# Splat attention in strips, its row maxima as three bf16 pieces, and differential attention finished on GpSimd

**Trace summary.** The page is one execution under the profiler, slowest core; times in us unless marked ns, Lnnn a source line. Parts: engine busy times, 40 slices in busy tenths (PEclk is TensorE's granted clock), DMA queues, the critical chain, the costliest instruction groups (busy, mean ns, idle before and its releaser), DMA issues. The chain is left out here.

```text
span 3965.5 us, 58977 instructions
## 1 busy us (share of the span) xinstructions
PE 3487.0 (88%) x21108; PEld 2113.7 (53%) x21108; DVE 2082.8 (53%) x5917; ACT 1319.3 (33%) x3253; POOL 433.8 (11%) x996
## 2 busy tenths in 40 slices
PE   8989899995799998557777777899997999899998
PEld 5656566663566655344545544444444665544444
DVE  4444444554465653478779796333334654433343
ACT  2333232330254444039576684100000444200000
POOL 0000000001111111006142343000001000000000
PEclk9999999996699997579899998999998999899999
DMA  2111111110000000010000001121210000111211
GB/s 67 48 36 48 37 46 38 45 38 6 13 2 2 2 2 1 6 40 2 2 2 1 2 2 52 14 43 31 45 18 14 2 1 10 51 27 31 45 30 31
DMA packets 34787, 92.37 MB, mean 23 GB/s; under 512 B 6244, under 2 KB 11492, under 8 KB 31976
## 3 DMA queue, kind: packets, MB, share of 16 engines
q1 hardware_dynamic: 31464, 80.69, 8.5%
q0 software_dynamic: 3072, 8.39, 0.7%
HBM read 69.93 MB, written 2.10 MB: 18 GB/s over the span
## 5 line engine op out<-in xcount | busy, mean ns | idle before, releaser
L1890 DVE CUSTOM_DVE_ANT_0 differential_added<-bank,differential_mask 128x384 f32<-128x384 f32 (+3 forms) x512 | 229.8, 488 | 162.8 <-PE bank L1703 157.6
L1703 PE MATMUL bank<-differential_k_strip,differential_q_strip 32*128 32x128 f32 (+3 forms) x1024 | 276.7, 519 | 23.8 <-DVE differential_q_rows L1890 23.0
L1116 ACT ACTIVATE splat_probs<-bank,splat_neg_max 128x128 f32<-128x128 f32 (+3 forms) x512 | 270.2, 543 | 42.9 <-DVE splat_neg_max L1310 40.7
L2342 ACT ACTIVATE moe_silu<-bank 128x512 f32<-128x512 f32 x64 | 38.2, 597 | 738.9 <-PE bank L2237 738.9
L696 DVE COPY big_pT<-bank 128x128 f32<-128x128 f32 (+3 forms) x256 | 125.7, 491 | 290.1 <-PE bank L546 288.9
L1725 PE MATMUL bank<-differential_q_strip,differential_k_strip 32*128 32x512 f32 (+3 forms) x1024 | 278.0, 498 | 0.0
L1792 ACT ACTIVATE differential_pT<-bank 128x512 f32<-128x512 f32 (+1 forms) x384 | 186.8, 525 | 220.6 <-PE bank L1725 219.9
L523 PE MATMUL bank<-x_normed_T,big_w 128*128 128x512 f32 x512 | 251.6, 616 | 0.0
L639 ACT ACTIVATE big_probs<-bank,big_neg_max 128x128 f32<-128x128 f32 (+3 forms) x256 | 134.3, 527 | 336.3 <-DVE big_neg_max L683 336.3
L1310 DVE TENSOR_REDUCE splat_neg_max<-bank 128x1 f32<-128x128 f32 (+3 forms) x512 | 226.3, 484 | 36.1 <-PE bank L1005 35.4
L2230 PE MATMUL bank<-moe_xeT,moe_w 128*128 128x512 f32 x512 | 236.9, 606 | 0.0
(11 more groups left out here) (364 smaller groups left out, 7403.3 us busy)
## 6 DMA issues: line engine op xcount, KB each, us to landing
big_w<-in_big_w SPq DMA_DIRECT2D x64, 449.0 KB, 3.2
moe_w<-in_moe_w SPq DMA_DIRECT2D x16, 1248.0 KB, 5.7
moe_rep<-moe_softT SPq DMA_DIRECT2D x128, 128.0 KB
big_wo<-in_big_wo POOLq DMA_DIRECT2D x64, 128.0 KB, 2.3
moe_sw<-in_moe_shared SPq DMA_DIRECT2D x2, 1088.0 KB, 5.8
x_resid<-in_x SPq DMA_DIRECT2D x1, 2048.0 KB, 8.4
out<-x_resid SPq DMA_DIRECT2D x1, 2048.0 KB, 7.5
splat_pT<-in_splat_pos SPq DMA_DIRECT2D x1, 1024.0 KB, 6.0
```

The lines of the kernel that those rows point to most:

```text
L1116: nc.scalar.activation(probs[m][:, n % (LAG + 1), 0:width], c.bank[:, 2 * m + n % DEEP, 0:width], ACT.Exp, bias=neg_max[m][:, n:n + 1], ac ...
L1703: last = nc.tensor.matmul(c.bank[:, S_BANKS[lane % len(S_BANKS)], at:at + (i + 1) * P], q_strip[rows, s % 2, i * P:(i + 1) * P], k_strip[m ...
L1890: last = nc.vector.tensor_tensor_reduce(added[:, lane % len(S_BANKS), at:at + width], bank[:, at:at + width], mask[:, T - width:T], 1.0, - ...
```

**Timings so far.**

- Time, median of 3 runs: 3976.28 us (3970.42 to 3986.61)
- Profiled execution: 3967.24 us, span 3965.5 us
- Granted TensorE clock, mean: 0.928 of full speed
- TensorE matmul busy: 3487.0 us (88%)
- VectorE busy: 2082.8 us (53%)
- ScalarE busy: 1319.3 us (33%)
- GpSimd busy: 433.8 us (11%)

**Reference program.**

```python
def differential(x):                       # 32 score maps of 8 channels, two to a head
    probs = softmax(q @ k.T / sqrt(8) + causal).reshape(B, H, 2, T, T)
    attn = (probs[:, :, 0] - lam * probs[:, :, 1]) @ v
    attn = attn * rsqrt(mean(attn * attn, -1) + 1e-6) * g_subln * (1 - LAMBDA_INIT)
    return attn @ Wo + bo

def splat(x):
    scores = q @ k.T / sqrt(16)
    std_out = out_proj(softmax(where(mask, scores, neg)))
    gauss(u) = exp(-0.5 * sum((u - pos) ** 2) / scales ** 2)     # 8 splats to a head
    dirp(u) = tanh((u - pos) @ dirn)
    splat_attn = (amp * gauss(q)) @ gauss(k).T + strength * (amp * gauss(q) * dirp(q)) @ (gauss(k) * dirp(k)).T
    gsa_out = out_proj(softmax(where(mask, scores + sensitivity * splat_attn, neg)))
    return (1 - blend) * std_out + blend * gsa_out
```

**Change tried.** Splat attention moves to `build_strips`: its heads have 16 channels of q or k and 16 of features in one strip; the first map's score matmul reads the first 16 rows, the second map's all 32. There is no free channel for the maximum, so `split_tops` cuts the two maxima of a row into three bf16 pieces each, and a bf16 matmul subtracts them in PSUM. ScalarE drains and squares q and k; features are made by VectorE for the first batch and by GpSimd for the others. In differential attention the addition of the two maps and the normalisation of a group go from VectorE to GpSimd. The zero fills of q rows (and, in rope, of k rows) cover only the padding.

```diff
-    MOMENTS, NORMED, FIRST_T, PROJECT = (-44, -42, -38, -34) if not two else (-60, -57, -52, -48)
+    MOMENTS, NORMED, FIRST_T, PROJECT = {"rope": (-44, -42, -38, -34), "differential": (-60, -57, -52, -48),
+                                         "splat": (-92, -89, -84, -80)}[kind]
+    ARGUED, BENT = -64, -40
...
+        if kind == "splat":
+            made = (("q", QH), ("k", KH), ("qf", D), ("kf", D), ("v", VH))
...
-            plan.append((first - 9, "q strip", b, g))
-            plan += [(first - 7 + 2 * i, f"k strip {i}", b, g) for i in range(maps)]
-            plan.append((first + span + 4, "q2 strip", b, g))
+            plan += [(first - 3 - 2 * (len(strips) - i), f"{what} strip", b, g) for i, what in enumerate(strips)]
+            plan.append((first + span + 4, f"{topped} top strip", b, g))
...
+                queries = top_strip[:, s % 2, :]
+                if kind == "splat":
+                    for i, at in KEY_LANES[lane_kind]:
+                        nc.tensor.matmul(bank[:, at:at + T - i * P], minus[rows, m, :], queries[rows, i * P:T],
+                                         start=False, stop=False, skip_group_check=True)
+                    queries = strip["q"][:, s % 3, :]
+                keys = strip["k2" if m and kind == "differential" else "k"][:, s % 3, :]
+                rows = strip_rows(j, m)
...
+            def split_tops(s):
+
+                place = lambda piece: top_rows[:, s % 2, :, :, :].rearrange("p t h (m d) -> p t h m d", m=2)[:, :, :, :, piece]
+                left = tops_left[:, :, :, :]
+                after(dve, max_ready, (s + 1) * span)
+                link(nc.vector.tensor_copy(place(0), tops[:, s % 2]))
+                link(nc.vector.tensor_tensor(left, tops[:, s % 2], place(0), ALU.subtract))
+                link(nc.vector.tensor_copy(place(1), left))
+                link(nc.vector.tensor_tensor(left, left, place(1), ALU.subtract))
+                nc.vector.tensor_copy(place(2), left).then_inc(split_ready.sem, 1)
...
+        def arguments(eng, ops, link, b):
+
+            per_splat = lambda a: a.rearrange("p (a n) -> p a n", a=1).broadcast_to([P, 2 * NT, H1 * 8])
+            by_tile = lambda a: a[:, :, :, :, :].rearrange("p s t h n -> p (s t) (h n)")
+            wait_drained(eng, "kf", b, 1)
+            link(ops.tensor_tensor(by_tile(gauss), by_tile(gauss), per_splat(half_p2[:, :]), ALU.subtract))
+            link(ops.tensor_tensor(by_tile(tilt), by_tile(tilt), per_splat(p_dir[:, :]), ALU.subtract))
+            ops.tensor_tensor(by_tile(gauss), by_tile(gauss), per_splat(held["logs"][:, 0, :]), ALU.mult)
+            ops.tensor_tensor(by_tile(tilt), by_tile(tilt), per_splat(inv_norm[:, :]), ALU.mult).then_inc(args_ready.sem, 1)
...
+            def combine(s):
+
+                b, g = divmod(s, NG)
+                out = attn[:, b % 2, :, g * HG * DH1:(g + 1) * HG * DH1].rearrange("p t (h d) -> p t h d", d=DH1)
+                wait_drained(pool, "rows", b, g * maps + 1)
+                last = nc.gpsimd.tensor_tensor(out, out, second[:, :, :, :], ALU.add)
+                last.then_inc(combined.sem, 1)
+
+            def scale_outputs(s):
+
+                b, g = divmod(s, NG)
+                out = attn[:, b % 2, :, g * HG * DH1:(g + 1) * HG * DH1].rearrange("p t (h d) -> p t h d", d=DH1)
+                by_tile = lambda a: a[:, :, :].rearrange("p (t h) d -> p t h d", t=NT)
+                after(pool, combined, s + 1)
+                nc.gpsimd.tensor_tensor(by_tile(square), out, out, ALU.mult).then_inc(square_ready.sem, 1)
+                link(nc.gpsimd.tensor_tensor(out, out, by_tile(gain), ALU.mult))
+                after(pool, sums_of_squares, s + 1)
+                link(nc.gpsimd.tensor_scalar(mean_sq[:, :], mean_sq[:, :], 1.0 / DH1, RMS_EPS, ALU.mult, ALU.add))
+                link(nc.gpsimd.tensor_tensor(rms[:, :], mean_sq[:, :], halves[:, :], ALU.pow))
+                scale = rms[:, :].rearrange("p (t h a) -> p t h a", t=NT, a=1).broadcast_to([P, NT, HG, DH1])
+                nc.gpsimd.tensor_tensor(out, out, scale, ALU.mult).then_inc(group_done.sem, 1)
...
-            nc.gpsimd.memset(q_rows[:, :, :, :, :], 0.0).then_inc(zeroed.sem, 1)
-            nc.gpsimd.memset(k_rows[:, :, :, :], 0.0).then_inc(zeroed.sem, 1)
+            if kind == "differential":
+                nc.gpsimd.memset(q_rows[:, :, :, :, :].rearrange("p b t h (m d) -> p (b t h) m d", m=2)[:, :, :, dk:], 0.0)\
+                  .then_inc(zeroed.sem, 1)
+                nc.gpsimd.memset(k_rows[:, :, :, :], 0.0).then_inc(zeroed.sem, 1)
+            elif kind == "rope":
+                nc.gpsimd.memset(q_rows[:, :, :, :, DH1:], 0.0).then_inc(zeroed.sem, 1)
+                nc.gpsimd.memset(k_rows[:, :, :, :].rearrange("p b t (h d) -> p (b t h) d", d=STRIP)[:, :, DH1:], 0.0)\
+                  .then_inc(zeroed.sem, 1)
...
-            elif stage in ('rope', 'differential'):
+            elif stage in ('rope', 'differential', 'splat'):
                 build_strips(c, stage, ins)
```

More of the change, by code:

```diff
@@ L1535, in owner @@
     def owner(what):
-        if what in ("q", "k", "rows", "y") or what == "v" and kind == "differential":
+        if what in ("q", "k"):
+            return "scalar" if kind == "splat" else "vector"
+        if what in ("qf", "kf", "rows", "y") or what == "v" and kind == "differential":
             return "vector"
@@ L1572, in build_strips @@
         sb = lambda name, shape, dt=F32: c.sb(f"{kind}_{name}", shape, dt, ctx=ctx)
-        held = {n: sb(n, list(ins[f"{kind}_{n}"].shape)) for n in loads}
-        STEP = DH1 if two else 0
+        held = {n: sb(n, list(ins[f"{kind}_{n}"].shape)) for n in loads if n not in ("pos", "dir", "wq_out", "wk_out")}
+        STEP = DH1 if kind == "differential" else 0
         q_rows = sb("q_rows", [P, 2, NT, H1, STRIP])
@@ L1577, in build_strips @@
         v_rows = sb("v_rows", [P, 2, NT, VH // DH1, STRIP])
-        q_strip = sb("q_strip", [P, 2, T])
-        q2_strip = sb("q2_strip", [P, 2, T])
-        k_strip = [sb(f"k_strip{i}", [P, 3, T]) for i in range(maps)]
+        strip = {what: sb(f"{what}_strip", [P, 2 if what == topped else 3, T]) for what in strips}
+        top_strip = sb("top_strip", [P, 2, T], BF16 if kind == "splat" else F32)
         mask = sb("mask", [P, T])
@@ L1587, in build_strips @@
         row_inv = sb("row_inv", [P, NT, HG])
+        if two:
+            second = sb("second", [P, NT, HG, DH1])
+            small = sb("small", [P, 8])
         attn = sb("attn", [P, 2, NT, D])
@@ L1626, in _, with make_feature_weights @@
         def _(pe):
+            def make_feature_weights():
+                for n in ("wq_out", "wk_out", "blocks"):
+                    after(pe, loaded[n], 16)
+                for side in range(2):
+                    for k in range(KD):
+                        for half in range(KD):
+                            at = k * D + half * P
+                            last = nc.tensor.matmul(c.bank[:, side, at:at + P],
+                                                    w_out["wq_out" if side == 0 else "wk_out"][:, half, k * P:(k + 1) * P],
+                                                    held["blocks"][:, half, :], start=True, stop=True)
+                last.then_inc(feature_w_filled.sem, 1)
             def project(bank, what, part):
-                w = held[f"w{what}"]
+                w = feature_w[:, "qk".index(what[0])] if what in ("qf", "kf") else held[f"w{what}"]
                 n = w.shape[-1]
@@ L1654, in fill @@
                     last = project(bank, what, part)
-                elif what in ("q strip", "q2 strip"):
-                    if what == "q strip":
-                        wait_drained(pe, "q", b, wide(QH)[-1])
-                    else:
[L1659 to L1666, removed]
+                elif what.endswith("strip"):
+                    source = what.split()[0]
+                    if n == number[f"{strips[0]} strip", 0, 0]:
+                        after(pe, zeroed, zeroed.per)
+                    heads = slice(part * HG, (part + 1) * HG)
+                    if source == "m":
+                        after(pe, split_ready, b * NG + part + 1)
+                        for t in range(NT):
+                            last = nc.tensor.matmul(bank[:, t * P:(t + 1) * P],
+                                                    top_rows[:, part % 2, t, :, :].rearrange("p h d -> p (h d)"),
+                                                    c.ident_bf[:, :], start=True, stop=True)
+                    else:
+                        if "top" in what:
+                            after(pe, max_ready, (b * NG + part + 1) * span)
+                        elif kind == "splat":
+                            after(pe, featured, b + 1)
+                        wait_drained(pe, source[0], b, wide(QH if source == "q" else KH)[-1])
+                        if source == "q":
```

(85 more changed lines are left out.)

204 lines of the change are left out of this document (158 added, 46 removed).

**Outcome.** Change in run time: -2.8%.

The kernel takes 3866.15 us (median of 4 runs, 3860.05 to 3869.4) against 3979.33 us before in the same rounds: a ratio of 0.9716 (0.9695 to 0.9737), 113 us faster, more than three times what was forecast and outside the range. The profiled execution took 3865.12 us, with a span of 3863.4 us and a mean granted clock of 0.925.

A forecast was written before the change was run, and what follows sets the result against it. TensorE was taken to bound differential attention, no engine splat attention. Splat: 590 + 16 + 65 + 20 + 13 - 4 = 700 us against 728, 28 saved; with 5 from fills about 33, so 3943 us, range 3895 to 3990.

The forecast's parts named there:

- the differential stage plus additions: Splat stage: on the differential schedule it was forecast at 700 us against 728, so 28 us saved.
- the base: Splat stage: starts from the differential stage's 590 us, plus some 16 us to bring both windows to the same point.
- the subtraction: Splat stage: 512 bf16 matmuls that subtract the maxima, some 0.136 us each, about 70 us without overlap, taken as 65.
- the lead: Splat stage: the longer feature chain ahead of the first lane was put at 13 us more.
- projections: Splat stage: feature projections at 7.07 us a batch, partly paid back, about 20 us for three batches overlapping with lanes.
- 4 at the end: Splat stage: the shorter finishing at the end was to give back about 4 us.
- Moving the finishing of a group off VectorE: Differential attention: moving it to GpSimd frees an engine with slack, VectorE being busy 33.01 of 50 us.
- The shorter fills: Differential attention and rope: filling only the padding halves GpSimd fills of 3.51 us, saving about 5 us.
- The way in which the time would end on the other side: Splat stage: rotating banks make TensorE wait and subtraction costs double, about 40 us more, 4015 us; slower was given 0.15.

**Why the prediction was wrong.**

The direction was right and the size was not: 33 us were forecast and 113 measured. The main cause of the measured outcome is that the splat stage's batches now overlap. Before, the score lanes stood still at each of the three borders between batches, 77 us at the first, while one batch ended and the next was projected and split. In the strips this work runs beside lanes, and the period of a batch falls from 176 to 136.5 us. With the batches put apart again, and nothing else changed, the kernel took 4074.53 us instead of 3866.15 in its one run, and the lanes of a batch alone took 105 us, no less than the 99 us of before, though at a granted clock of 0.79 where those had 0.98. The other cause is that most of TensorE's waits for VectorE in differential attention are gone: that stage is 21 us shorter. The granted clock of TensorE, which the prediction did not consider, added to the second gain and took back part of the first.

- *The stage was costed by the differential stage plus additions.* This way of reasoning held: it led to the forecast of a gain, and its base carried the overlap without naming it. But the base itself fell, and the largest addition, the subtraction, was far too high. Brought to the same start, the prediction had 606 us for the differential stage, plus 13 for the lead (the longer way to the first lane), 65 and 20 for subtraction and projections, less 4 at the end: 700, where the kernel before took 728. The stage took 643: a base of 585, 19 for the lead, 20 for subtraction and projections together over the first three batches, 31 for the last batch, less 12 at the end. The additions are the splat stage of the kernel after against its differential stage: from the first normalisation to the first maximum 40.6 us, against 21.8 for the differential stage of the kernel before; from one batch's first maximum to the next 122.1, 136.5 and 136.5 us against 113.1, 131.1 and 130.5; the last batch's maxima 137.1 against 106.5; from the last maximum to the end of the stage's window (1584 and 2327 us) 60 against 72.

- *Moving the finishing of a group off VectorE was said to free an engine that has slack, and was given no gain.* This step failed. VectorE was busy 33 of 50 us, but the finishing stood in its queue ahead of maxima for which TensorE waited, 15 times and 20.5 us in 400 us; after the change 4 such waits of 10.9 us are left. Two of these, of 4.65 us, are new: GpSimd, busy with the finishing, is late with a power that VectorE needs for the next batch's normalisation. A TensorE that is busy 47 of 50 us was read as the limit; the missing 3 us were these waits, and afterwards it was busy 50 of 50. The differential stage fell by 21 us: its maxima took 27.5 us less (508.7 before, 481.2 after), 18.8 of them in the last batch, where the granted clock rose from 0.91 to 1.00, and its end took 6.5 us more. With the finishing alone put back on VectorE the kernel took 3904.16 us, 38 more than with the whole change; one of its four runs took 3953.47 us, so that this price is less certain than the others.

- *The subtraction was priced at 65 us, one matmul after the other at 0.13 us.* This term was mis-sized, and it is the largest error of the sum: subtraction and projections were put at 85 us together and came to 20 over the first three batches, with up to 31 more in the last. At the full clock one subtracting matmul costs 0.04 us, read over 29 of them, or about 21 us for all 512; a second set of them cost 0.06 us each. The Trainium skill says in "TensorE: Matmul & The Clock Gate", in Part 3 on packing small matmuls, that matmuls on different groups of 32 rows run at the same time, and that four of them with 512 columns were 3.07 times as fast. The trace here is in line with it: the added time is a third to a half of the matmul's own length (0.04 and 0.06 over 0.13).

- *What the clock does was left out.* Without the subtraction the kernel took 3954.15 us, 88 more than with it, because the granted clock over the splat lanes was 0.75 instead of 0.93. With the subtraction issued twice it took 3874.67 us, only 9 more, at 0.97. So the subtraction pays for itself several times over by what TensorE is granted. The clock also took back part of the gain: in the last batch of the splat stage, which has no next batch's projections among its lanes, the clock was 0.66 for 85 us, and the batch took 137.1 us where the differential stage's last one took 106.5. TensorE is shown busy for 84.34 of those 85 us; 0.66 is the mean of stretches at the two levels, 1.2 and 2.4 GHz. The lack of projections does not explain it by itself: the last projections were over at 2053 us and another batch's outputs at 2064 us, and from there TensorE did lanes alone at the full clock, until it fell at 2159 us; and the differential stage's last batch, also without projections, had the full clock throughout its lanes. Issuing the subtraction twice brought these 85 us to 1.00 and the batch to 118.0 us, so at least 19 of its 31 us over the differential stage's last batch are the clock.

- *The shorter fills were put at 5 us.* They brought nothing. GpSimd's fill is shorter by 1.7 us, but the first matmul of the stage waits for the load of the future mask, in differential attention already before and in rope now: it starts 14.55 us after rope's block begins, and before the change 14.40 us.

- *The way in which the time would end on the other side* was TensorE held by the two rotating banks while features are made, and a subtraction at double the price, at 4015 us. Neither happened: TensorE was busy 50.00 of 50 us in the middle of the splat stage, and even with twice the number of subtracting matmuls the kernel took only 9 us more.

What stays open is how the 208 us of the batches put apart divide between lost overlap and lost clock: the first border had 0.72 of the clock, and the lanes behind it 0.79. By the estimate that all of the missing clock cost time, the overlap alone is still worth 20 us at each of three borders (74 and 83 us at full clock against a period of 136.5). Open too is what makes the clock fall: the runs show that in the splat lanes it changes with the number of subtracting matmuls, and not by what mechanism.

**What to carry to other kernels.**

Before adding up what a new schedule costs, look for stretches of the old one where the unit of work does not appear at all; here 77 us of a 176 us period had no lane in it, and closing such gaps was the largest part of the gain. An engine at 94% with another one at 66% is not proof that the second is free: look at what waits end on it, and where its work stands in the queue, and look again on the engine that the work moves to. Where a stage is bound by TensorE, read its granted clock beside its busy time before pricing a matmul that is added or left out, and time the variant with it doubled as well as the one without it.

**What was not expected of the hardware.**

Leaving out 512 bf16 matmuls made the kernel 88 us slower, and issuing them twice only 9 us slower. In the splat lanes the mean granted clock was 0.75 without them, 0.93 with them and 0.97 with twice as many, while TensorE was shown as busy for 603.75 of 612, 528.33 of 534 and 541.99 of 543 us. Full busy time in the records was thus no sign of a full clock: in 1801 to 1900 us of the kernel without them it was 97.56 of 99 us at 0.61.
